# An attention kernel's start: setup block removed, weights loaded and split in pieces, rotary tables shared by both heads

### What is the reference?

```python
qkv = x @ w_qkv                              # (16, 512, 256) @ (256, 3072)
q, k = l2norm(q) * q_scale, l2norm(k) * k_scale
bq = windows(q, 128) * 8.0
bk, bv = look_around(windows(k, 128)), look_around(windows(v, 128))   # previous, own, next window
bq = bq * cos(qf) + rotate_half(bq) * sin(qf)         # rotate_half(x1, x2) = (-x2, x1)
bk = bk * cos(freqs) + rotate_half(bk) * sin(freqs)
sim = where(window_mask, NEG, bq @ bk.T)
out = softmax(sim) @ bv
x = layernorm(x + out @ w_out)
# then: int8 layer, linear attention, low-rank ternary layer, each with residual and layernorm
```

### What was edited?

- The setup block is gone. The load of x (in two halves) is the first on its queue, the second half's transposes use another PSUM bank, and the block's work stands inside the attention block.
- The weights come in five pieces, of pairs 0, 1, 2 and 3, 4 and 5, 6 and 7. Each is split by ACT (high), POOL and DVE (low) at its own place: piece 0 ahead of the first projection, piece 1 behind the second rotation, piece 2 ahead of the first softmax, pieces 3 and 4 behind the first exponentials (on POOL in halves 0 and 2 of the first sequence).
- The tables hold one head each for q and k; both heads read the same columns. Gain and sign are in the host's table, two VectorE products over 128 x 1024 elements apply the scales. The sine product reads its halves unswapped, and the sum on POOL reads that product with the halves swapped.
- The first transposes of q and k stand between the projections of pair 1, and the third rotation of pair 1 stands behind DVE's copy of the transposed q.

```diff
...
 def broadcast_rows(ap, n):
     return ap.rearrange('(a n) -> a n', a=1).to_broadcast([P, n])
-def setup_attention(nc, io, mem):
-    s = semaphores(nc, 'set1', 'load', 'late', 'hi_act', 'zero')
...
-        @block.scalar
-        def _(e):
-            e.preload_act_table_set('natural_log_exp_and_others')
-            for dst, src in loads:
-                e.dma_start(dst, src).then_inc(s['load'], 16)
-            for c in range(DC):
-                e.wait_ge(arrived[c], 16)
-                e.activation(mem['whi'][:, c, :], stages[c], ACT.Copy).then_inc(s['hi_act'], 1)
-            e.wait_ge(s['load'], 16 * len(loads))
-
-        @block.gpsimd
...
-        @block.vector
-        def _(e):
-            e.wait_ge(s['load'], 16 * len(loads))
-            trig = mem['trig']
-            for g, (gain, scale) in enumerate(((-Q_GAIN, mem['q_scale']), (1.0, mem['k_scale']))):
-                for t in range(TT):
-                    for h in range(2):
-                        col = (2 * g + h) * DH
-                        e.scalar_tensor_tensor(mem['cos'][:, t, col:col + DH], trig[:, t, 2 * g, :], gain,
-                            scale[:, :], ALU.mult, ALU.mult)
-                        swapped = scale[:, :].rearrange('p (s d) -> p s d', s=2)[:, ::-1, :]
-                        e.scalar_tensor_tensor(mem['sin'][:, t, col:col + DH].rearrange('p (s d) -> p s d', s=2),
-                            trig[:, t, 2 * g + 1, :].rearrange('p (s d) -> p s d', s=2), gain, swapped, ALU.mult,
-                            ALU.mult)
-            e.wait_ge(s['hi_act'], 2)
-            low_part(e, 1)
...
 def run_attention(nc, io, mem, psum):
...
+    PIECES = [[0], [1], [2, 3], [4, 5], [6, 7]]
+    w_in = [nc.alloc_semaphore(f'att_w_in{k}') for k in range(len(PIECES))]
+    w_raw = [mem['stage'][:, :], flat(mem['ot'])[:, 0:3 * HD]]
+
+    def piece_columns(k):
+        return slice(PIECES[k][0] * 3 * PW, (PIECES[k][-1] + 1) * 3 * PW)
+
+    x_first = [nc.alloc_semaphore(f'att_x_first{k}') for k in range(2)]
+
+    def dma_piece(e, k, c):
+        e.dma_start(w_raw[c][:, piece_columns(k)], io['wqkv0'][:, c, piece_columns(k)]).then_inc(w_in[k], 16)
+
+    def act_weights_high(e, k):
+        e.wait_ge(w_in[k], 16 * DC)
+        for c in range(DC):
+            e.activation(whi[:, c, piece_columns(k)], w_raw[c][:, piece_columns(k)],
+                ACT.Copy).then_inc(g['wh_act'], 1)
+
+    def weights_low(e, k, c, event):
+        e.wait_ge(g['wh_act'], DC * k + c + 1)
+        e.tensor_tensor(wlo[:, c, piece_columns(k)], w_raw[c][:, piece_columns(k)],
+            whi[:, c, piece_columns(k)].bitcast(F32), ALU.subtract).then_inc(g[event], 1)
+
+    def pool_weights_low(e, k):
+        weights_low(e, k, 0, 'wl_pool')
+
+    def dve_weights_low(e, k):
+        weights_low(e, k, 1, 'wl_dve')
+
+    def pool_mask(e):
...
+    def dve_tables(e):
+        e.wait_ge(g['scale_in'], 32)
+        e.wait_ge(g['trig_in'], 16)
+        scales = mem['scales'][:, :, :].rearrange('p k d -> p (k d)').unsqueeze(1).to_broadcast([P, TT, 2 * DH])
+        for j in range(2):
+            last = e.tensor_tensor(pair_tables(mem['rot'], j), pair_tables(mem['trig'], j), scales, ALU.mult)
+        last.then_inc(g['trig_dve'], 1)
+        e.wait_ge(g['trig_dve'], 1)
+
+    def pair_tables(t, j):
+        return t[:, :, 2 * j:2 * j + 2, :].rearrange('p t k d -> p t (k d)')
+
+    def rotary(t, j):
+        return mem['rot'][:, t, 2 * j:2 * j + 2, :].unsqueeze(2).to_broadcast([P, 2, 2, DH])
+
     w1_in = [nc.alloc_semaphore(f'att_w1_in{k}') for k in range(2)]
     W1_FIRST, W1_COUNT = (8, 2 * DC * 2)
     w1_hi, w1_lo = (mem[k][:, :, :, :].rearrange('p w c n -> p (w c n)') for k in ('w1_hi', 'w1_lo'))
...
         k = 2 * at.p + at.u - W1_FIRST
         return k if at.last and 0 <= k < W1_COUNT else None
+    def x_bank(seq, k):
+        return TP if (seq, k) == (0, 1) else QK
+
     def pe_x(e, seq, k):
-        e.wait_ge(g['x_in'], 16 * (seq + 1))
+        if seq:
+            e.wait_ge(g['x_in'], 16 * seq)
+        else:
+            e.wait_ge(x_first[k], 16)
+        if (seq, k) == (0, 0):
+            e.wait_ge(g['ident_in'], 16)
         for c in range(DC):
             for t in range(2):
                 col = (2 * c + t) * P
-                last = e.transpose(QK[:, col:col + P], mem['xin'][:, 2 * k + t, c * P:(c + 1) * P], ident[:, :])
+                last = e.transpose(x_bank(seq, k)[:, col:col + P], mem['xin'][:, 2 * k + t, c * P:(c + 1) * P],
+                    ident[:, :])
         last.then_inc(g['xt_pe'], 1)
     def pe_project(e, seq, m, p, t, c):
...
             e.wait_ge(g['xl_dve'], 2 * seq + 1 + t // 2)
         if c == 0 and due(TT * m + t - 1):
             e.wait_ge(g['rot_dve'], TT * m + t - 1)
+        if (seq, t, c) == (0, 0, 0):
+            piece = [p in pairs for pairs in PIECES].index(True)
+            e.wait_ge(g['wl_pool'], piece + 1)
+            e.wait_ge(g['wl_dve'], piece + 1)
         for k, (a, w) in enumerate(((xhi, whi), (xhi, wlo), (xlo, whi))):
             last = e.matmul(PJ[t % 2][:, 0:3 * PW], a[:, c, t * P:(t + 1) * P],
                 w[:, c, p * 3 * PW:(p + 1) * 3 * PW], start=c == 0 and k == 0, stop=c == DC - 1 and k == 2,
...
     def pe_out_project(e, seq, k):
         if k:
             e.wait_ge(g['op_dve'], 2 * seq + 1)
+        elif seq == 0:
+            e.wait_ge(g['wo_in'], 16)
         for t in range(2):
             for c in range(HC):
                 last = e.matmul(QK[:, t * DIM:(t + 1) * DIM], ot[:, c, (2 * k + t) * P:(2 * k + t + 1) * P],
...
     def act_x(e, seq, k):
         e.wait_ge(g['xt_pe'], 2 * seq + k + 1)
-        e.activation(token_half(xhi, k), QK[:, :].rearrange('p (c n) -> p c n', c=DC),
+        e.activation(token_half(xhi, k), x_bank(seq, k)[:, :].rearrange('p (c n) -> p c n', c=DC),
             ACT.Copy).then_inc(g['xh_act'], 1)
     def act_project(e, m, p, t):
...
     def act_o_evacuate(e, n, p):
         e.wait_ge(g['pv_pe'], n + 1)
+        if n == 0:
+            e.wait_ge(g['wl_dve'], len(PIECES))
         e.activation(ot[:, p, :], QK[:, :], ACT.Copy).then_inc(g['ot_act'], 1)
     def act_next_weights(e, k):
...
     def dve_x(e, seq, k):
         e.wait_ge(g['xh_act'], 2 * seq + k + 1)
-        e.tensor_tensor(token_half(xlo, k), QK[:, :].rearrange('p (c n) -> p c n', c=DC),
+        e.tensor_tensor(token_half(xlo, k), x_bank(seq, k)[:, :].rearrange('p (c n) -> p c n', c=DC),
             token_half(xhi, k).bitcast(F32), ALU.subtract).then_inc(g['xl_dve'], 1)
     def dve_rotate(e, m, t):
         e.wait_ge(g['sq_act'], TT * m + t + 1)
         if due(TT * m + t - 1):
             e.wait_ge(g['rot_pool'], TT * m + t - 1)
-        qk = PJ[t % 2][:, 0:2 * PW]
-        e.tensor_tensor(ra[:, t % 2, :], qk, mem['cos'][:, t, :], ALU.mult)
-        half = 'p (h s d) -> p h s d'
-        last = e.tensor_tensor(rb[:, t % 2, :].rearrange(half, h=4, s=2),
-            qk.rearrange(half, h=4, s=2)[:, :, ::-1, :], mem['sin'][:, t, :].rearrange(half, h=4, s=2), ALU.mult)
+        heads = 'p (k h d) -> p k h d'
+        qk = PJ[t % 2][:, 0:2 * PW].rearrange(heads, k=2, h=2)
+        e.tensor_tensor(ra[:, t % 2, :].rearrange(heads, k=2, h=2), qk, rotary(t, 0), ALU.mult)
+        last = e.tensor_tensor(rb[:, t % 2, :].rearrange(heads, k=2, h=2), qk, rotary(t, 1), ALU.mult)
         last.then_inc(g['rot_dve'], 1)
     def dve_norms(e, m):
...
     def pool_rotate(e, m, par, t):
         e.wait_ge(g['rot_dve'], TT * m + t + 1)
-        e.tensor_tensor(qr[par][:, t, :], ra[:, t % 2, :], rb[:, t % 2, :], ALU.add).then_inc(g['rot_pool'], 1)
+        half = 'p (h s d) -> p h s d'
+        e.tensor_tensor(qr[par][:, t, :].rearrange(half, h=4, s=2), ra[:, t % 2, :].rearrange(half, h=4, s=2),
+            rb[:, t % 2, :].rearrange(half, h=4, s=2)[:, :, ::-1, :], ALU.add).then_inc(g['rot_pool'], 1)
     def pool_k_norm(e, m, par):
         e.wait_ge(g['rn_act'], m + 1)
...
             pool_rotate(e, n + 2, p % 2, w)
         if at.at(1, 0) and not at.first:
             norm.rstd(e, at.b - 1)
+        if at.first and (at.at(0, 1) or at.at(2, 1)):
+            pool_weights_low(e, 3 + p // 2)
         if w1_piece(at) is not None:
             pool_next_weights(e, w1_piece(at))
     x_tiles = io['x'].rearrange('(b t p) d -> b p t d', t=TT, p=P)
...
             def store(seq):
                 e.wait_ge(norm.sems['y_act'], seq + 1)
                 e.dma_start(y_tiles[seq + 1], mem['res'][:, :, :]).then_inc(g['y_out'], 16)
-            e.dma_start(mem['xin'][:, :, :], x_tiles[0]).then_inc(g['x_in'], 16)
+            for k in range(2):
+                e.dma_start(mem['xin'][:, 2 * k:2 * k + 2, :], x_tiles[0][:, 2 * k:2 * k + 2]).then_inc(x_first[k],
+                    16)
+            for k in range(len(PIECES)):
+                dma_piece(e, k, 0)
+                if k == 0:
+                    e.dma_start(mem['trig'], io['trig'].rearrange('(t p) k d -> p t k d',
```

(77 more changed lines are left out.)

### What does the profiler show before the change?

The page is one execution under the profiler, slowest core; times in us unless marked ns, Lnnn a source line. Parts: engine busy times, 40 slices in busy tenths (PEclk is TensorE's granted clock), DMA queues, the critical chain, the costliest instruction groups (busy, mean ns, idle before and its releaser), DMA issues. The chain is left out here.

```text
span 3157.7 us, 62313 instructions
## 1 busy us (share of the span) xinstructions
PE 2991.6 (95%) x21167; PEld 2490.5 (79%) x21167; DVE 2366.3 (75%) x6865; ACT 2165.6 (69%) x5664; POOL 1655.0 (52%) x2222
## 2 busy tenths in 40 slices
PE   5999999999999999999999996799999999999986
PEld 4888888888888888888888885578888888888874
DVE  5877877877877877877877875787777777777764
ACT  4765765765766765765765764577888888788874
POOL 3655655654654654654655654344555554555455
PEclk9999999999999999999999999799999999999999
DMA  2000000000000000000000001100000000000000
GB/s 82 8 15 15 15 15 15 15 15 15 15 15 15 15 15 15 15 15 15 15 14 15 9 21 50 59 14 8 14 14 15 21 21 14 14 14 14 8 14 21
DMA packets 50042, 57.63 MB, mean 18 GB/s; under 512 B 2848, under 2 KB 47920, under 8 KB 49472
## 3 DMA queue, kind: packets, MB, share of 16 engines
q1 hardware_dynamic: 47056, 51.78, 5.2%
q10 hardware_dynamic: 2672, 1.87, 0.2%
HBM read 36.86 MB, written 16.78 MB: 17 GB/s over the span
## 5 line engine op out<-in xcount | busy, mean ns | idle before, releaser
L567 POOL TENSOR_SCALAR a_ex<-a_ex,a_rc 128x384 f32<-128x384 f32 (+1 forms) x1024 | 531.1, 532 | 720.3 <-DVE a_rc L482 720.2
L380 ACT ACTIVATE a_ex<-a_sm,a_nm 128x384 f32<-128x384 f32 (+1 forms) x1024 | 572.2, 560 | 63.0 <-DVE a_nm L475 50.7
L475 DVE CUSTOM_DVE_ANT_0 a_sm<-sc,a_mask,a_rn 128x384 f32<-128x384 f32 (+1 forms) x1024 | 531.2, 545 | 10.5 <-PE sc L261 10.5
L386 ACT ACTIVATE a_pt<-tp 128x256 f32<-128x256 f32 (+1 forms) x512 | 219.8, 429 | 310.8 <-PE tp L272 310.8
L230 PE MATMUL pj<-a_whi,a_xhi 128*128 128x384 f32 x1024 | 398.4, 389 | 2.0 <-DVE a_rb L454 2.0
L1521 POOL TENSOR_TENSOR b_alo<-b_ring,b_ahi 128x512 fp32r<-128x512 f32 x128 | 169.0, 1320 | 438.7 <-DVE b_ring L1386 391.6
L552 POOL TENSOR_TENSOR a_qr<-a_ra,a_rb 128x256 f32<-128x256 f32 x512 | 367.1, 731 | 27.0 <-DVE a_rb L454 24.0
L230 PE MATMUL pj<-a_whi,a_xlo 128*128 128x384 f32 x1024 | 347.3, 339 | 0.0
L261 PE MATMUL sc<-a_kT,a_qT 64*128 64x384 f32 (+1 forms) x2048 | 345.2, 455 | 1.9 <-DVE a_pt L487 0.7
L230 PE MATMUL pj<-a_wlo,a_xhi 128*128 128x384 f32 x1024 | 346.2, 338 | 0.0
L487 DVE COPY a_pt<-sc 128x256 f32<-128x256 f32 (+1 forms) x512 | 251.2, 491 | 91.9 <-PE sc L272 90.7
(11 more groups left out here) (206 smaller groups left out, 7947.3 us busy)
## 6 DMA issues: line engine op xcount, KB each, us to landing
a_xin<-x SPq DMA_DIRECT2D x16, 512.0 KB, 3.9
a_xres<-x SPq DMA_DIRECT2D x16, 512.0 KB, 3.8
y<-a_res SPq DMA_DIRECT2D x16, 512.0 KB, 2.9
b_y<-y SPq DMA_DIRECT2D x16, 512.0 KB, 3.8
out<-b_y SPq DMA_DIRECT2D x16, 512.0 KB, 2.9
a_xin<-wqkv SPq DMA_DIRECT2D x8, 256.0 KB, 2.7
a_pt<-wqkv SPq DMA_DIRECT2D x1, 1536.0 KB, 6.7
a_ot<-wqkv SPq DMA_DIRECT2D x1, 1536.0 KB, 10.4
```

The lines of the kernel that those rows point to most:

```text
L380: e.activation(ex[h][w][:, 0:width], sm[h][w % 2][:, 0:width], ACT.Exp, bias=nm[:, w, h:h + 1], scale=-1.0, accum_out=rs[:, w, h:h + 1]).t ...
L386: e.activation(pt[0][w][:, 0:width], TP[:, 0:width], ACT.Copy).then_inc(g['pt_act'], 1)
L475: e.tensor_tensor_reduce(out=sm[h][w % 2][:, 0:width], in0=SC[w % 2][h][:, 0:width], in1=mem['mask'][:, off:off + width], scale=rn[:, par, ...
L567: e.tensor_scalar(row, row, 0.0, rc[:, w, h:h + 1], ALU.add, ALU.mult).then_inc(g['exn_pool'], 1)
```

### What were the times without the change?

| | before |
|---|---|
| time, median of 3 runs (lowest to highest) | 3158.1 us (3157.86 to 3162.62) |
| profiled execution: its time, its span | 3159.5 us, 3157.7 us |
| PE, DVE, ACT, POOL busy, share of the span | 95%, 75%, 69%, 52% |
| first 1/40 of the span (79 us): PE, DVE, ACT, POOL, in tenths | 5, 5, 4, 3 |
| first issue of a load of x, of its copy for the residual | 24.73 us, 25.16 us |
| issue of both weight halves; of the trigonometric table | 0.72 and 1.17 us; 0.74 us |
| issue to landing: weight halves; table; first x | 6.7 and 10.4 us; 12.3 us; 4.0 us |

### Faster or slower?

The edit hardly moved the run time (-0.41%).

| | before | changed |
|---|---|---|
| time, median of 6 runs (lowest to highest) | 3158.6 us (3155.93 to 3162.71) | 3145.49 us (3144.58 to 3149.81) |
| profiled execution: its time, its span | 3159.5, 3157.7 us | 3145.44, 3143.6 us |
| first projection starts | 32.04 us | 13.01 us |
| first values of pair 0 start | 66.47 us | 50.04 us |

The changed kernel is faster: the ratio is 0.9959, 95% interval 0.9949 to 0.9969, that is 13 us, and 14.1 us between the two profiled spans.

The account below looks back on a forecast made before the run. The prediction took TensorE to bound steady attention (98.36 of 100 us busy) and put the gain at the start: first projection 22.5 us earlier, less 4.5 given back, is 18 us, so 3140 us, range 3132 to 3149.

Parts of the forecast that it names:

- Steady attention does not change: Steady attention: TensorE is the bound, so the rotation's DVE and POOL instructions, with unchanged element counts, should change nothing.
- the strongest case for slower: 512 rotations lengthened by repeated table reads or POOL's swap; transposes wait 0.2 us a pair, 26 us: 3166 us; slower 0.04.
- First projection at 9.5 us: Kernel start: x asked for at 0.7 us, there near 5, small piece 0 splits; first projection 22.5 us earlier.
- The split of the weights of pairs 2 and 3 ahead of the first softmax: First softmax: ACT 1.4 us and DVE 0.84 ahead of it, DVE's 2.13 us wait hides some; about 1.5 us lost.
- The splits for pairs 4 to 7 behind the first exponentials: Behind the first exponentials: 2.8 us on ACT delay the last rotation, for which TensorE already waits 2.27 us; 3 us lost.
- The new order of the second pair and the clock: Early projections: second pair's split and lower clock in more gaps lose 1 us; the earlier transposes give back 1.

### Why was the prediction right in direction and range, and its gain 4 to 5 us too high?

**Main cause.** The kernel became 13 us faster (ratio 0.9959, 0.9949 to 0.9969; 14.1 us between the two spans) because the first projection starts at 13.01 us instead of 32.04, and that is mostly the split of the weights in pieces: with all weights in one piece, and the rest of the change kept, the first projection started at 29.63 us and the span was 3154.5 us. Against that kernel the pieces bring 16.6 us at the first projection and cost 8.5 us later: at the fourth pair of heads they are worth 8.2 us of 14.0. That kernel waits for both halves of the weights before it splits either, so against whole weights split as they land the pieces would bring less; this was not measured. Moving the load of x alone to the front was worth nothing that can be measured (1.0005, 0.9996 to 1.0014): the first projection moved by 0.19 us, since the setup block now ended at 28.28 us instead of 24.46, and that ate TensorE's shorter wait for x. The forecast was 3140 us, 18 us of gain; measured were 3145.49 us, and 14.0 us in the account of the two timelines.

**Steady attention does not change: right.** The prediction said that the shared tables and the swap on POOL would change nothing where TensorE is busy 98 of 100 us. The rotation's three instructions took 419, 415 and 735 ns (420, 415 and 731 before), and the stretch from 100 to 200 us is the same. So the strongest case for slower did not come: no rotation got longer.

**First projection at 9.5 us: missed by 3.5 us.** The prediction had the splits of x done at 8.3 us and put nothing for a wait for the first piece of the weights, which was to land "among the other transfers"; this is the step that failed, by 2.5 us. The piece was there only at 10.85 us, because two loads of 32 KB, each one row of 256 bytes read for all 128 partitions, stood ahead of it on ACT's queue; the transfer rate fell from 373 to 66 GB/s while they were in flight. With these loads left out the rate stayed at 250 GB/s and more and the first projection started at 9.37 us. With them behind the piece it started at 10.30 us, but the tables came later and only 1.4 us were left at the first values. The other 1.0 us is the piece's own split: 2.16 us (10.85 to 13.01), where an eighth of the whole splits' times makes 1.2. The two ACT copies took 0.52 and 0.51 us, not 0.35, and DVE's low part 1.04, not 0.42, beside POOL's. That the kernel without the loads comes so near the forecast 9.5 is thus in part luck: this split was as long there, and x's splits ended earlier than forecast, at 7.84 us.

**The split of the weights of pairs 2 and 3 ahead of the first softmax: 1.5 us forecast, 2.4 measured.** I took 0.84 us for DVE's low part, a quarter of the whole one; it took 2.05 us, as it started beside POOL's low part of the same piece and ended 0.8 us behind it. With all weights in one piece it shows plainly: DVE 7.27 us instead of 3.35, ending 3.2 us behind POOL's. The Trainium skill, page "SBUF — State Buffer", section "Who interferes with whom", says that a VectorE instruction with two SBUF inputs contends with a GpSimd instruction that reads SBUF, and that the second to start blocks until the first has ended. The trace agrees, with these numbers.

**The splits for pairs 4 to 7 behind the first exponentials: 3 us forecast, 3.3 measured.** The four ACT copies (2.9 us, from 33.45 to 36.39) delayed the last rotation, as forecast, and DVE's low part held it for another 0.5 us, which the forecast had not; TensorE's wait for it grew from 2.27 to 5.02 us.

**Left out of the sum: 2.4 us.** POOL's low parts of the weights for pairs 4 to 7 stand in two halves of the first sequence, ahead of a rotation sum that TensorE's transposes wait for (1.14 us each); two pairs took 14.0 us instead of 12.8. Put ahead of the softmax products, where POOL waits 2 us anyway, they cost nothing there: both pairs took 12.8 us, and the span was 3139.5 us in one run.

**The new order of the second pair and the clock: net nothing forecast, 3.3 us gained.** The prediction set 1 us gained by the order against 1 us lost to the second piece's split and the clock. From first projection to first scores it took 14.61 us instead of 17.87. With the old order put back it took 16.38 us, so the order brought 1.8 us; the other 1.5 go with the clock, granted at 1.00 there and at 0.90 before: behind a wait of 1.7 us in the middle of the stretch ten projection products took 3.36 us at 0.50 in the kernel before, and 1.85 us at 1.00 with the old order put back. With x alone moved, in the old order and with the old wait of 1.7 us, the clock was 1.00 too, so this part is no merit of the change. Without these 1.5 us the time would be near 3147 us by this account, still inside the range; that gains nobody had forecast hide part of the misses is luck.

The sum: forecast -22.5 + 1.5 + 3 + 1 - 1 = -18 us; measured -19.0 - 3.3 + 2.4 + 3.3 + 0.2 + 2.4 = -14.0 us.

### What carries over to other kernels?

- At a kernel's start look at which engine's chain ends last, not at which operand is asked for last: asking for x earlier only moved the wait, while making the first piece of the weights small brought up to 16.6 us there. Work that is deferred is then paid for wherever it stands ahead of something TensorE waits for; look for an engine's own gap of that length, as the 2 us of POOL's.
- Put broadcast loads of small rows behind the first loads that something waits for, or away from the start: 64 KB of them slowed all transfers for 3.5 us and more here. With x alone moved there was no such fall, so look at the transfer rate of your own kernel.
- A split that runs on DVE beside one on POOL, both reading SBUF, is to be costed as one behind the other.

### What I had not expected of the hardware

- Two loads of 32 KB, one row repeated over 128 partitions, went with a fall from 373 GB/s to 31 to 185 for 3.5 to 4 us, while the 16 DMA engines were busy only half of the time (0.48, against 0.99 without the loads).
- Four issues of loads by ACT took 4.65 us (2.01 without the two small loads), and ACT's first split, which stood behind them, started at 7.45 us, though TensorE's transposes for it had ended at 5.1.
- A DVE instruction with both operands in SBUF did not run slower beside POOL's but waited for its end: 3.77 us instead of 0.21 for a product of 64 columns, ending at 20.8 us, when POOL's ended at 20.7.
- The granted clock of TensorE moved parts of unchanged code by some us between two kernels: 142.3 us at 0.98 against 138.8 at 1.00 for the last stretch before the first output, and 17.87 us at 0.90 against 15.81 at 1.00 from the first projection to the first scores. In the experiment that moved x alone it gave 3.5 us and took them back.
